# Subtracting the row maximum through a row of the queries, in place of shift products

**Profile.** The page is one execution under the profiler, slowest core; times in us unless marked ns, Lnnn a source line. Parts: engine busy times, 40 slices in busy tenths (PEclk is TensorE's granted clock), DMA queues, the critical chain, the costliest instruction groups (busy, mean ns, idle before and its releaser), DMA issues.

```text
span 2277.2 us, 42528 instructions
## 1 busy us (share of the span) xinstructions
PE 2097.8 (92%) x15696; PEld 1524.2 (67%) x15696; DVE 1401.2 (62%) x3263; ACT 1316.9 (58%) x3499; POOL 709.7 (31%) x780
## 2 busy tenths in 40 slices
PE   0799999999988999999989999999999899999997
PEld 0577776666666777766667777666666677777665
DVE  4577666546545776665667776664554576766653
ACT  3556566535466665666666666644444665666665
POOL 0445444100014444440134454421000254444201
PEclk9999999969889999999999999997975999999998
DMA  8301000000000010010000010010000000000000
GB/s 304 129 2 52 19 20 25 19 1 1 1 1 1 1 52 11 20 33 11 7 10 4 15 47 2 20 43 1 1 1 1 1 1 15 11 1 1 2 1 10
DMA packets 14266, 51.05 MB, mean 22 GB/s; under 512 B 1800, under 2 KB 5584, under 8 KB 10896
## 3 DMA queue, kind: packets, MB, share of 16 engines
q1 hardware_dynamic: 14064, 48.33, 6.3%
HBM read 35.74 MB, written 12.58 MB: 21 GB/s over the span
## 4 chain that ended last, share of the span: by engine, by line
PE 78%; DVE 8%; ACT 7%; issue 3%; DMA 2%; POOL 1%; SPq 0%; ACTq 0%; POOLq 0%; DVEq 0%
PE ps_s L815 11%; PE ps_o L911 10%; PE ps_w L892 10%; PE ps_x L713 5%; PE ps_x L640 5%; PE ps_s L873 5%; PE ps_o L931 4%; PE ps_w L835 4%; PE ps_x L642 3%; PE ps_x L641 3%; PE ps_x L756 3%; PE ps_s L854 2%; PE ps_w L640 2%; PE ps_w L641 2%; PE ps_w L642 2%
## 5 line engine op out<-in xcount | busy, mean ns | idle before, releaser
L1275 POOL TENSOR_TENSOR pr<-pr,rden 128x512 f32<-128x512 f32 x512 | 526.0, 1042 | 704.6 <-DVE rden L1235 704.6
L1020 ACT ACTIVATE pr<-ps_s,negmax 128x256 f32<-128x256 f32 x1024 | 477.2, 472 | 431.3 <-DVE negmax L1211 420.7
L1239 DVE COPY pt<-ps_w 128x512 f32<-128x512 f32 x512 | 351.5, 687 | 182.0 <-PE ps_w L892 173.8
L1211 DVE TENSOR_REDUCE negmax<-ps_s 128x2 f32<-128x512 f32 x512 | 350.6, 685 | 122.9 <-PE ps_s L815 122.4
L892 PE MATMUL ps_w<-ident,pr 128*128 128x128 f32 x2048 | 318.0, 278 | 22.1 <-DVE pt L1239 17.9
L815 PE MATMUL ps_s<-qk 64*128 64x256 f32 x2048 | 293.5, 405 | 27.4 <-ACT qk L1051 25.3
L892 PEld LDWEIGHTS ps_w<-ident,pr 128*128 128x128 f32 x2048 | 235.3, 141 | 95.6 <-issue 48.1
L1031 ACT ACTIVATE pr<-ps_s 128x512 f32<-128x512 f32 (+1 forms) x384 | 195.0, 561 | 167.4 <-PE ps_s L873 166.7
L911 PE MATMUL ps_o<-pt,v 128*64 128x256 f32 x2048 | 277.5, 392 | 0.0
L815 PEld LDWEIGHTS ps_s<-qk 64*128 64x128 f32 x2048 | 179.8, 187 | 82.4 <-issue 50.6
L1020 ACT ACTIVATION_READ_ACCUMULATOR pr<-ps_s,negmax 128x1 f32 x1024 | 203.9, 199 | 0.0
(11 more groups left out here) (162 smaller groups left out, 3638.8 us busy)
## 6 DMA issues: line engine op xcount, KB each, us to landing
qk_ring<-qk_scratch SPq DMA_DIRECT2D x9, 1024.0 KB, 5.6
qk_scratch<-qk_ring SPq DMA_DIRECT2D x6, 1024.0 KB, 12.2
wo_ring<-in_wo SPq DMA_DIRECT2D x8, 512.0 KB, 3.4
wv_ring<-wv_scratch SPq DMA_DIRECT2D x4, 768.0 KB, 5.1
wv_ring<-wv_scratch SPq DMA_DIRECT2D x3, 1024.0 KB, 4.9
qk_ring<-qk_scratch SPq DMA_DIRECT2D x3, 768.0 KB, 8.2
v<-in_wq SPq DMA_DIRECT2D x3, 512.0 KB, 10.3
qk_scratch<-qk_ring SPq DMA_DIRECT2D x2, 768.0 KB, 18.6
```

What stands on the lines that cost most here:

```text
L1020: last = act.activation(weights(u, ab)[:, t, :], scores_bank(u, ab)[:, t, :], ACT.Exp, bias=negmax[:, u % SM_N, ab, t:t + 1], accum_out=de ...
L1211: dve.tensor_reduce(negmax[:, u % SM_N, ab, :], scores_bank(u, ab)[:, :, :], AX.X, ALU.max, negate=True).then_inc(max_ready.sem, 1)
L1239: dve.tensor_copy(turned(u, ab)[:, :], ps_t).then_inc(pt_ready.sem, 1)
L1275: pool.tensor_tensor(w[:, :, :], w[:, :, :], over_den.unsqueeze(2).to_broadcast([P, NT, S]), ALU.mult).then_inc(pn_ready.sem, 1)
```

**Starting point.**

| what | value |
|---|---|
| time, median of 2 runs | 2260.84 us (2250.74 to 2270.94) |
| the profiled execution: time, span | 2278.94 us, 2277.2 us |
| busy in the span: TensorE (PE) | 2097.8 us, 92% |
| VectorE (DVE), ScalarE (ACT), GpSimd (POOL) | 1401.2, 1316.9, 709.7 us |
| mean granted clock of TensorE | 0.951 |
| chain that ended last | PE 78%, DVE 8%, ACT 7%, issue 3%, DMA 2% |

**Computes.**

```python
x = _L0_xattn_ref(x, ctx_768, ...)          # self, cross, GEGLU; 64 wide
x = _L1_xattn_ref(x, ctx_768, masks, ...)   # self (causal), cross, GELU; 8 wide
x = _L2_xattn_ref(x, ctx_768, ...)          # self, cross, GEGLU; 64 wide
x = _L3_xattn_ref(x, ctx_768, ...)          # cross, GELU; 8 wide

# the attention of the eight-wide layers
scores = jnp.einsum('bhqd,bhkd->bhqk', q * SCALE, k)
probs = jax.nn.softmax(scores, axis=-1)
attn = jnp.einsum('bhqk,bhkd->bhqd', probs, v)
```

**Modification.** The keys get a row of ones (row 25 of each block of 32) through the bias columns. The negated maximum is written into column 25 of a head's block in a zeroed tile, `negrow`; when both units of a quad are in, two transposes bring it onto the partitions and one addition puts it into the queries' tile as row 25. The scores with the keys on the partitions then hold the shift, and the shift products are gone. `score_columns` and `exps_turned` move back by one step and `output_quad` by one; the plan gets two empty steps (`LAG`) where a 64-wide phase follows an eight-wide one. The key masks move to one tile, at partition 32 times the batch's slot.

```diff
+LAG = 2
     # plan()
+    for b, (p, s) in enumerate(BLOCKS):
+        if b and PHASES[p][2] and not PHASES[BLOCKS[b - 1][0]][2]:
+            at += LAG
+        first[p, s] = at
+        at += PAIRS
...
-            put(kind, [ht], lo=at - (11 if kind == "v" else 16), ...)
+            put(kind, [ht], lo=at - (11 if kind == "v" else 12), ...)
...
-                odt = put("odt", slot=k - 13 + 4 * g, p=p, s=s, g=g)
-            y = put("y", [put("oT", [odt], slot=k + 1, p=p, s=s)], due=k + 4, p=p, s=s)
+                odt = put("odt", slot=k - 11 + 4 * g, p=p, s=s, g=g)
+            y = put("y", [put("oT", [odt], slot=k + 3, p=p, s=s)], due=k + 6, p=p, s=s)
...
-        negshift = sb("negshift", [P, SM_N, 2, NT], F32R)
+        negrow = [sb(f"negrow{i}", [P, NT, P]) for i in range(2)]
...
     # TensorE, score_rows(u, i)
                 if small(u - 1):
                     pe.wait_ge(*shift_ready.after(u - 1))
+                    if k % 2 == 0:
+                        pe.wait_ge(*shift_kept.after(group_of(u - 1)))
...
+            def turn_shift(u, i):
+                if unit(u)[2] % 2 == 0:
+                    return
+                pe.wait_ge(*shift_ready.after(u))
+                over = [b for b in BIG_UNITS if STEP_OF[b] + 2 < i]
+                if over:
+                    pe.wait_ge(*pt_ready.after((over[-1], 1)))
+                for t in range(NT):
+                    last = pe.transpose(ps_t[:, t * P:(t + 1) * P], negrow[SMALL_UNITS.index(u) // 2 % 2][:, t, :], ident[:, :])
+                last.then_inc(turned_shift.sem, 1)
...
     # TensorE, score_columns(u)
+                pe.wait_ge(*shift_kept.after(group_of(u)))
...
-                pe.wait_ge(*shift_ready.after(u))
-                for ab in range(2):
-                    for t in range(NT):
-                        shift = negshift[:, u % SM_N, ab, t:t + 1].to_broadcast([P, P])
...
-                        last = pe.matmul(o, shift, one, start=False, stop=(t == NT - 1))
...
     # TensorE, the loop of steps
                 if small(one):
-                    score_columns(one)
+                    turn_shift(one, i)
+                if small(three_ago):
+                    output_quad(three_ago)
                 if big(two):
                     turn_p(two, 0, i)
                 if big(now):
...
                 side_work(2 * i)
+                if small(two):
+                    score_columns(two)
...
-                if small(two):
-                    output_quad(two)
                 side_work(2 * i + 1)
...
     # ScalarE, the loop of steps
-                if small(one):
-                    exps_turned(one, 0)
-                    exps_turned(one, 1)
...
                 for q in SLOT.get(2 * i, []):
                     piece(q)
+                if small(two):
+                    exps_turned(two, 0)
+                    exps_turned(two, 1)
...
     # VectorE
+            def keep_shift(u):
+                p, s, k = unit(u)
+                if k % 2 == 0:
+                    return
+                dve.wait_ge(*turned_shift.after(group_of(u)))
+                rows_q = qs[s % 2][:, k // 2, :]
+                dve.tensor_tensor(rows_q, ps_t[:, 0:S], f32(rows_q), ALU.add).then_inc(shift_kept.sem, 1)
...
                 if big(four_ago):
                     keep_output(four_ago)
+                if small(one):
+                    keep_shift(one)
...
     # layout()
+            if name.startswith("kb"):
+                fix[:, 1, c - q0] = r32 == 25
```

More of the change, by code:

```diff
@@ L134, in plan @@
     pieces = []
-    first = {(p, s): PAIRS * b for b, (p, s) in enumerate(BLOCKS)}
+    first, at = {}, 0
+    for b, (p, s) in enumerate(BLOCKS):
[3 more added lines that the diff above has]
+        at += PAIRS
     def put(kind, after=(), slot=None, lo=-100, due=None, **kw):
@@ L160, in inputs_of @@
         for kind, j, due in (("k", 0, -4), ("q", 0, -4), ("v", 0, 0), ("k", 1, 2), ("q", 1, 2)):
-            put(kind, [ht], lo=at - (11 if kind == "v" else 16), due=at + due, p=p, s=s, j=j, h=ht)
+            put(kind, [ht], lo=at - (11 if kind == "v" else 12), due=at + due, p=p, s=s, j=j, h=ht)
         if needs_ones(p, s):
@@ L245, in plan @@
             q["key"] = ("bias", q["of"]["id"]) if q["kind"] == "bias" else ("ones", q["p"], q["s"])
-    return pieces, {u: u for u in range(UNITS)}
+    return pieces, {u: first[unit(u)[0:2]] + unit(u)[2] for u in range(UNITS)}
 ORDER, STEP_OF = plan()
@@ L372, in build @@
         causal = sb("causal", [P, P], BF16)
-        mask_rows = sb("mask_rows", [1, P], BF16)
+        mask_rows = sb("mask_rows", [P, P], BF16)
         x = [sb(f"x{s}", [P, NT, D]) for s in range(SLOTS)]
@@ L378, in build @@
         c_in = [sb(f"c_in{i}", [C, S]) for i in range(2)]
-        m_in = [sb(f"m_in{i}", [1, 2, S], U8) for i in range(2)]
-        mask = [sb(f"mask{s}", [1, 2, S], BF16) for s in range(SLOTS)]
+        m_in = sb("m_in", [P, 2, S], U8)
+        mask = sb("mask", [P, 2, S], BF16)
         ht = [sb(f"ht{s}", [P, 2, S], F32R) for s in range(SLOTS)]
@@ L419, in build @@
         wv_dram = nc.dram_tensor("wv_scratch", [4, P, 2, INNER], F32, kind="Internal").ap()
-        CONST_OPS = 6
+        CONST_OPS = 7
         SETUP_CONSTS = 4
@@ L453, in build @@
         shift_ready = Tally(sem("shift_ready"), SMALL_UNITS)
+        turned_shift = Tally(sem("turned_shift"), [g for g in GROUPS if not PHASES[g[0]][2]])
+        shift_kept = Tally(sem("shift_kept"), [g for g in GROUPS if not PHASES[g[0]][2]])
         max_ready = Tally(sem("max_ready"), BIG_HALVES)
@@ L546, in load_inputs @@
                 sp.dma_start(c_in[i][:, :], a["c"][n]).then_inc(xin[i], 16)
-                sp.dma_start(m_in[i][:, :, :], a["m"][n:n + 1]).then_inc(xin[i], 16)
+                r = 32 * (n % SLOTS)
+                sp.dma_start(m_in[r:r + 1, :, :], a["m"][n:n + 1]).then_inc(xin[i], 16)
             load_inputs(0)
@@ L768, in piece @@
                         if masked:
-                            last = pe.matmul(o, mask_rows[:, :], mask[s][:, p % NP - 2, :], start=False, stop=True)
+                            last = pe.matmul(o, mask_rows[32 * s:32 * s + 1, :], mask[32 * s:32 * s + 1, p % NP - 2, :], start=False, stop=True)
                 elif kind == "v":
@@ L853, in score_columns @@
                         r = 64 * (k % 2) + 32 * ab
-                        pe.matmul(banks[ab][:, kt * S:kt * S + S - q0], ks[s % 2][r:r + 32, g, kt * P:(kt + 1) * P],
-                                  qs[s % 2][r:r + 32, g, q0:S], start=(kt == 0), stop=False)
+                        last = pe.matmul(banks[ab][:, kt * S:kt * S + S - q0], ks[s % 2][r:r + 32, g, kt * P:(kt + 1) * P],
+                                         qs[s % 2][r:r + 32, g, q0:S], start=(kt == 0),
+                                         stop=(kt == NT - 1 and not causal_unit(u)))
                 if causal_unit(u):
@@ L858, in score_columns @@
                         o = banks[ab].rearrange("p (n c) -> p n c", c=S)[:, :, 0:P]
-                        pe.matmul(o, causal[:, :], ident_bf[:, :].unsqueeze(1).to_broadcast([P, NT, P]),
-                                  start=False, stop=False)
-                pe.wait_ge(*shift_ready.after(u))
-                for ab in range(2):
-                    for t in range(NT):
-                        shift = negshift[:, u % SM_N, ab, t:t + 1].to_broadcast([P, P])
[L865 to L872, removed]
-                        last = pe.matmul(o, shift, one, start=False, stop=(t == NT - 1))
+                        last = pe.matmul(o, causal[:, :], ident_bf[:, :].unsqueeze(1).to_broadcast([P, NT, P]),
+                                         start=False, stop=True)
                 last.then_inc(s_ready.sem, 1)
@@ L1053, in _ @@
             for i in range(FIRST_STEP, LAST_STEP + 1):
-                now, one, after = UNIT_AT.get(i), UNIT_AT.get(i - 1), UNIT_AT.get(i + 1)
-                if small(UNIT_AT.get(i - 3)):
-                    keep_od(UNIT_AT[i - 3])
-                if small(one):
-                    exps_turned(one, 0)
-                    exps_turned(one, 1)
+                now, two, after = UNIT_AT.get(i), UNIT_AT.get(i - 2), UNIT_AT.get(i + 1)
+                if small(UNIT_AT.get(i - 4)):
+                    keep_od(UNIT_AT[i - 4])
                 if big(now):
@@ L1083, in _ @@
             const(dve.tensor_copy(causal[:, :], xn[0][:, 0, :]))
-            const(dve.tensor_copy(mask_rows[:, :], xn[0][0:1, 1, :]))
+            const(dve.tensor_copy(mask_rows[:, :], xn[0][:, 1, :]))
             q0, q1 = COLS[f"qb{SMALLS[0]}_0"], COLS["mq"]
@@ L1088, in _ @@
             const(dve.tensor_tensor(tmp, cols[:, q0:q1], pr[0][:, 0, 0:q1 - q0], ALU.mult))
+            for one in negrow:
+                ins = dve.memset(one[:, :, :], 0.0)
+            const(ins)
             dve.wait_ge(const_done, CONST_OPS - 1)
@@ L1139, in piece @@
                     tick(dve.tensor_copy(x[s][:, :, :], x_in[s % 2][:, :, :]))
```

(8 more changed lines are left out.)

**Effect.** The kernel now needs 5.9% more time.

The changed kernel takes 2410.91 us (median of 11 runs, 2385.05 to 2424.56), the kernel before 2272.79 us in the same comparison (10 runs, 2250.74 to 2286.72): ratio 1.0587, 95% interval 1.0537 to 1.0636. It is 5.9% slower by that ratio; the medians differ by 138 us. Some executions fall into a slower state at a lower granted clock: every ratio here is of the fast ones alone, every median is over all runs. The profiled execution took 2407.26 us, its span is 2405.4 us, and the mean granted clock is 0.866, against 0.951 before.

What follows compares the result with a forecast made beforehand. The prediction took TensorE to set the pace in the narrow phases, at most 114 us saved. Less 38 us of new waits and 15 us for passages and the end, 61 us remained: 2200 us, range 2150 to 2255 us.

Steps and rivals of the forecast that it cites:

- 114 us saved: Narrow phases: 152.7 us of shift products plus 14.1 us of waiting removed, minus 53 us of transposes; 114 us at most.
- The saving, 152.7 us of products and 14.1 us of waits: Narrow phases: removing 768 shift products saves 152.7 us of busy TensorE and 14.1 us of waiting ahead of them.
- Work taken from TensorE there is on the path: Width-eight phases: TensorE sets the pace, busy 224.68 and 230.67 of 240 us, so removing its work saves time.
- The transposes and the addition: Each of 96 quads: two TensorE transposes, 192 x 278 ns, about 53 us; one VectorE addition near 419 ns.
- New waits, forecast 38 us at the next quad's row scores: Row maximum, transpose and addition now precede the next quad's row scores: about 0.4 us of waiting per quad, 38 us.
- Passages and the end, forecast 15 us: Three narrow-to-wide passages get two empty steps each and the last quad ends a step later: an estimated 15 us.
- The other side: Narrow phases: narrower products and gaps keep TensorE's clock low, loss outweighs saving, near 2320 us; chance of slower 0.08.

**Why the prediction was wrong.**

The prediction was 2200 us, 61 us less than before, from a sum of 114 us saved and 53 us given back (38 in new waits, 15 in empty steps and the end). Measured: 138 us more. Two steps failed. The sum priced all work at the clock of the kernel before and left a lower clock to a rival with a chance of 0.08; and it overlooked one of the two places where TensorE now waits. The "narrow" phases below are those with heads of width eight, in four stretches of the span.

**Main cause: TensorE's clock in the narrow phases.** Over the four narrow stretches the granted clock, weighted by length, fell from 0.88 to 0.69, which at levels of 1.2 and 2.4 GHz means far more time at the lower one. The products that both kernels share took 832 us of busy TensorE in place of 650 (an estimated 13 us of that are products that moved in from the wide phases). The stretches' whole account is -152.7 us (shift products gone) + 53.1 (transposes) + 182 (the shared work) + 57 (idle) = +139 us, what they grew by. That the clock is a cause and no bystander is shown by putting back 768 products that only add zero: the changed kernel then took 2361.69 us in place of 2410.91, with more to do, its clock rose from 0.866 to 0.941, and the shared work fell from 832 to 642 us at no less idle time (127 us in place of 120). On this clock, the Trainium skill (TensorE: Matmul & The Clock Gate, section "What's actually happening") says that a gate on the chip sets it by how busy TensorE has lately been, and that activity releases it. The run with the zero products agrees as to activity; the profile's busy share doesn't show it, being 224.68 of 240 us at 0.86 before and 224.09 at 0.61 after; in the kernel before TensorE was busy for 20.00 of the 20 us from 460 to 480 us at a clock of 0.50.

**It takes the missing products and the new order together.** Leaving out the products alone, in the old order, gave 2213.6 us (ratio 0.9803) at a clock of 0.93. The new order with zero products in place of the old ones gave a ratio of 1.0401 at 0.941. Both together gave 1.0587 at 0.866: without the products the new order costs 8.0% (1.0587 / 0.9803), with them 4.0%. The 4.0% is what the new order costs near the old clock: idle time of 127 us where 63 us stood, and the transposes.

**The saving, 152.7 us of products and 14.1 us of waits.** "Work taken from TensorE there is on the path" is right in its sign, wrong in its size. The kernel before without its shift products gained 2.0% (its narrow stretches went from 866 to 800 us): 45 us came back as new idle time and 41 us through a clock of 0.82 in place of 0.88. The sum priced every product at the clock of the kernel before.

**The transposes and the addition.** Forecast 53 us and 419 ns; measured 53.1 us busy, and additions of 0.42 us. The addition is right; that the 53 came out is partly luck. It was 192 times the mean duration of the kernel's other transposes, 278 ns, but these overlap (2048 of them are busy for 318.0 us, 155 ns each), so counted as the 152.7 us were it would have been 30 us. The 192 new ones took 53.1 us at the lower clock and 41.8 us with the zero products, near the old one.

**New waits, forecast 38 us at the next quad's row scores.** There they were near it: along the chain from row maximum over transposes and addition to the next row scores TensorE waited 29.3 us (transposes for the maximum 14.1, row scores for the maximum 6.1 and for the addition 9.1). The sum overlooked a second place: the output product waited 39.0 us for exponentials, which the kernel before never did. Less the 14.1 us of old waits, the two make 54 of the 57 us by which idle time in the narrow stretches rose. The change moves the second scores behind the step's side work and the exponentials behind ScalarE's side pieces, so that a Gelu and two table loads of 1.28 us can stand ahead of them, while the output product comes early in the next step. Moving the scores and exponentials ahead of the side work again gave 2338.18 us (ratio 1.0217), the largest single step back; but idle time stayed (129 us after 120), as the waits moved to the forecast chain (65.5 us in place of 29.3), and the gain came as faster busy time.

**Passages and the end, forecast 15 us.** From the start of the last row scores of a narrow stretch to the first wide scores the trace has 6.0, 6.3 and 6.0 us before and 9.6, 11.6 and 9.6 after; from the last row scores to the end 26.8 and 31.7. Together 17.4 us, which lie within the four stretches' 139. Right.

**The other side.** The prediction named the clock as the strongest way to be wrong: "narrower products and new gaps leave TensorE at the low level", 2320 us, with a chance of 0.08 for slower. The mechanism was right; its chance and its size were too small. That the clock already dipped to 0.60 and 0.50 in stretches of 20 to 40 us without the change was the sign to price it by.

**What stays open.** Idle time doesn't tell why the new order lowers the clock so much once the products are out: the run with the products out of the old order idles 109 us of 800 at 0.82, the changed kernel 120 of 1005 at 0.69, the one with earlier exponentials 129 of 938 at 0.74. Long single waits differ too (the trace of the first has 4 over 2 us after the start-up, the changed kernel 14, the last 5), but the run with the zero products has 16 of them at 0.87, so long waits alone don't do it, and no run varied them by themselves at a fixed order.

**What to carry to other kernels.**

Before taking work off TensorE, look at the granted clock of the stretch: where it already dips, price the change at both levels, since here products that could be done without were part of what held the clock, and the busy share didn't show its loss. When a stage is moved back by a step, follow it through the queue of every engine that it passes: a consumer that moves closer to a producer standing behind side work gains a wait that no row of the old profile has (here 39.0 us).

**What was not expected of the hardware.**

Adding 768 products of 128 rows to a kernel whose TensorE was 90% busy made it 49 us faster (2410.91 to 2361.69), and as many of 32 rows did not (2398.24 us at best, against 2385.05 at best without any). In the run with the zero products, four scores of 32 rows and the four products of 128 rows behind them, of the same 256 columns and at the same time:

```profile
1094.31 0.50 PE L879 MATMUL ps_s<-qs,ks 32*128 32x256 f32 x4
1094.74 0.73 PE L898 MATMUL ps_s<-ident_r,zero 128*128 128x256 f32 x4
```

The narrow ones overlap: in pairs on different rows they start 3 to 4 ns apart, the wide ones 0.11 to 0.22 us. The Trainium skill (TensorE: Matmul & The Clock Gate, section "Part 3: Packing small matmuls — row/col tiling") states that products in distinct row groups run concurrently; the trace agrees. So 768 narrow products fill less of the engine's time than 768 wide ones (109.5 and 155.4 us busy); no run tells whether the rows or this time make the difference for the clock.
